# The packed up weights of a quantised FFN turned by the DMA queue instead of the tensor engine

**Profile.** How to read it: one execution, slowest core, us unless ns; L and a number is a source line. 1 busy time by engine, 2 the same in 40 slices (tenths; PEclk the granted TensorE clock), 3 DMA queues, 4 the chain that set the end, 5 groups by cost and what they waited for, 6 DMA issues and landing times.

```text
span 1274.6 us, 19564 instructions
## 1 busy us (share of the span) xinstructions
PE 1231.6 (97%) x6527; PEld 667.3 (52%) x6622; DVE 906.4 (71%) x1511; ACT 405.0 (32%) x588; POOL 337.1 (26%) x318
## 2 busy tenths in 40 slices
PE   2799999999999999999999999999999999999998
PEld 0677777777764444444444444444444444444443
DVE  7688888889977566666656666665566666656665
ACT  3344554445623222222222222222222222222221
POOL 1233444335512122111222221112122111222220
PEclk9899999999999999999999999999999999999999
DMA  3589999999942323333223233332223233223324
GB/s 104 177 251 293 290 290 296 278 285 303 317 161 73 70 69 72 70 80 88 64 64 72 68 74 78 81 74 64 68 68 75 69 80 87 64 64 72 72 62 105
DMA packets 141001, 162.26 MB, mean 127 GB/s; under 512 B 104796, under 2 KB 105006, under 8 KB 139694
## 3 DMA queue, kind: packets, MB, share of 16 engines
q1 hardware_dynamic: 140974, 161.92, 46.5%
HBM read 113.31 MB, written 25.49 MB: 109 GB/s over the span
## 4 chain that ended last, share of the span: by engine, by line
PE 91%; DVE 5%; DMA 2%; issue 1%; SPq 1%; ACT 0%; ACTq 0%; DVEq 0%
PE bank L1068 46%; PE bank L1082 21%; PE bank L849 18%; PE bank L866 2%; PE bank L835 2%; PE bank L1085 1%; DMA chunk<-in_x 1%; PE bank L1095 0%; DVE tail L789 0%; DVE tail L795 0%; DVE tail L799 0%; PE bank L871 0%; DVE chunk L1135 0%; DMA chunk<-k_rev 0%; DVE chunk L1125 0%
## 5 line engine op out<-in xcount | busy, mean ns | idle before, releaser
L1068 PE MATMUL bank<-wgu,rows 128*128 128x512 bf16 (+1 forms) x3009 | 596.9, 356 | 3.3
L1068 PEld LDWEIGHTS bank<-wgu,rows 128*128 128x128 bf16 x3072 | 291.3, 98 | 308.5 <-issue 6.8
L1125 DVE SCALAR_TENSOR_TENSOR chunk<-bank,sx_all,wide 128x512 f32<-128x512 f32 (+1 forms) x288 | 198.5, 708 | 251.0 <-PE bank L1068 251.0
L1229 POOL TENSOR_TENSOR w_int<-chunk,rounder 128x512 bf16<-128x512 f32 x186 | 174.5, 952 | 688.7 <-ACT chunk L1205 686.0
L1199 ACT ACTIVATE chunk<-chunk 128x512 f32<-128x512 f32 x192 | 112.3, 585 | 589.5 <-DVE chunk L1125 589.5
L1082 PE MATMUL bank<-wd,tail 128*128 128x512 bf16 x1271 | 284.3, 379 | 1.6
L849 PE MATMUL bank<-chunk 128*128 128x512 f32 (+7 forms) x1024 | 265.7, 413 | 1.1 <-DMA chunk<-k_rev 0.7
L849 PEld LDWEIGHTS bank<-chunk 128*128 128x128 f32 x1024 | 177.0, 191 | 88.1 <-issue 56.7
L1082 PEld LDWEIGHTS bank<-wd,tail 128*128 128x128 bf16 x1302 | 126.9, 98 | 146.3
L634 POOL TENSOR_TENSOR w_int<-wide,rounder 128x1024 bf16<-128x1024 f32 (+1 forms) x68 | 135.4, 2000 | 207.1 <-ACT wide L666 157.7
L1205 ACT ACTIVATE chunk<-chunk,h_inv 128x512 f32<-128x512 f32 x192 | 118.4, 665 | 80.5 <-DVE h_inv L1146 80.5
(11 more groups left out here) (136 smaller groups left out, 571.6 us busy)
## 6 DMA issues: line engine op xcount, KB each, us to landing
chunk<-k_rev SPq DMA_DIRECT2D x64, 512.0 KB, 7.0
tail<-in_x SPq DMA_DIRECT2D x62, 256.0 KB, 3.8
out_x<-tail SPq DMA_DIRECT2D x62, 256.0 KB, 3.2
wide<-in_L_ffn_w_gate SPq DMA_DIRECT2D x22, 512.0 KB, 6.5
wide<-in_L_ffn_w_up SPq DMA_DIRECT2D x22, 512.0 KB, 8.6
wide<-in_L_ffn_w_down SPq DMA_DIRECT2D x8, 1376.0 KB, 8.5
chunk<-in_x SPq DMA_DIRECT2D x34, 256.0 KB, 6.7
rows<-in_x SPq DMA_DIRECT2D x32, 256.0 KB, 6.4
```

Source lines behind the costliest of these rows:

```text
L1068: last = pe.matmul(bank[:, 0:n], xq[:, par, c, :], wgu[:, NC - 1 - c, first + cols.start:first + cols.stop], start=(c == 0), stop=(c == NC ...
L1125: dve.scalar_tensor_tensor(out=buf[j % 2][:, 0:n], in0=bank[:, 0:n], scalar=sx, in1=s[:, cols], op0=ALU.mult, op1=ALU.mult).then_inc(gu_sc ...
L1229: pool.tensor_tensor(h_int[:, piece(j)], h[:, par, piece(j)], rounder[:].to_broadcast([P, n]), ALU.subtract).then_inc(h_int_ready, 1)
```

**Old kernel.**

| what | value |
|---|---|
| median of 3 runs | 1277.08 us |
| profiled execution | 1276.4 us, span 1274.6 us |
| granted TensorE clock, mean | 0.997 of full speed |
| busy share of the span: PE, DVE, ACT, POOL | 97%, 71%, 32%, 26% |
| chain that ended last | PE 91%, DVE 5%, DMA 2%, issue 1%, SPq 1% |
| 160 to 200 us: PE, DVE, ACT, POOL busy of 40.00 us | 40.00, 33.85, 20.82, 17.47 us |
| 160 to 200 us: DMA share, GB/s | 1.01, 294 |
| 320 to 360 us (down weights): DMA share, GB/s | 0.91, 293 |
| TensorE turns of weight tiles (L866) | 528 matmul records, 39.3 us |

**Reference program.**

```python
def fake_quant(t, axis):
    s = jnp.max(jnp.abs(t), axis=axis, keepdims=True) / QMAX
    s = jnp.maximum(s, 1e-08)
    q = jnp.clip(jnp.round(t / s), -QMAX - 1.0, QMAX) * s
    return t + jax.lax.stop_gradient(q - t)

def qlinear(x, w):
    return jnp.einsum('bsh,oh->bso', fake_quant(x, axis=-1), fake_quant(w, axis=1))
...
y = jnp.fft.irfft(uf * kf[None], n=n)[..., :Lq]
y = (y + u * D[:, None]) * mask[:, None, :]
...
h = _silu(qlinear(y, w_gate)) * qlinear(y, w_up)
return x + qlinear(h, w_down)
```

**Modification.** The up half of each converted weight tile is no longer turned by TensorE and copied by ScalarE: SyncE issues one DMA transpose of 128 x 1024 bf16 (256 KB) from `w_int` straight into `wgu`, in its queue just ahead of the load of a later up tile. The gate half and the down weights keep the TensorE turn. The waits on `w_turned` and `w_placed` are counted anew, `w_moved` guards the up half of `w_int`, and SyncE's loop over this stage is unrolled.

```diff
--- before.py
+++ after.py
@@ -457,6 +457,7 @@
     w_inv_ready = sem("w_inv_ready")
     w_rounded = sem("w_rounded")
     w_int_ready = sem("w_int_ready")
+    w_moved = sem("w_moved")
     w_turned = sem("w_turned")
     w_placed = sem("w_placed")
     s_turned = sem("s_turned")
@@ -503,6 +504,10 @@
     def turn_cols(k):
 
         return slice(k * L, min(FC * P, (k + 1) * L))
+
+    def turns(i, k):
+
+        return i if gate_stage(i) else BATCHES * i + (GU_ITERS - BATCHES * DOWN_FIRST) + k
 
     def pieces(i, k):
 
@@ -538,6 +543,10 @@
             sp.dma_start(w_f32[:, slot(par, u)], (w_gate, w_up)[u][bass.ds(row_of(i), P), :]).then_inc(
                 w_loaded[2 * par + u], 16)
 
+        def move_up(i):
+            first = F + row_of(i)
+            sp.dma_start_transpose(wgu[:, :, first:first + P], w_int[:, L:2 * L]).then_inc(w_moved, 16)
+
         def load_down(i, par):
             sp.dma_start(w_f32[:, down_half(par)],
                          w_down[bass.ds((i - DOWN_FIRST) * P, P), :]).then_inc(down_loaded[down_slot(par)], 16)
@@ -559,8 +568,10 @@
 
                 sp.wait_ge(conv_done, 2 * i + 1)
                 load_t(i + 2, par, 0)
+            if gate_stage(i):
+                sp.wait_ge(w_int_ready, pieces(i, 1) + 1)
+                move_up(i)
             if gate_stage(i) and has(i, GU_ITERS - 2):
-                sp.wait_ge(w_int_ready, pieces(i, 1) + 1)
                 load_gu(i + 2, par, 1)
             if isinstance(i, int) and GU_ITERS - 2 <= i < GU_ITERS:
 
@@ -610,13 +621,18 @@
                              s_rows[0:DOWN_TILES, :]).then_inc(s_stored, 16)
                 sp.wait_ge(s_stored, 80)
 
-        run(sp, body, lambda: store_scales(0))
+        for i in range(DOWN_FIRST):
+            body(i, i % 2)
+        store_scales(0)
+        sp.wait_ge(w_moved, 16 * GU_ITERS)
+        for i in range(DOWN_FIRST, TILES):
+            body(i, i % 2)
         sp.wait_ge(xq_stored, 16 * TILES)
         sp.wait_ge(rows_loaded, 32)
         sp.wait_ge(scales_loaded, 32)
 
     def on_gpsimd(pool):
-        def unround(i, par, k, turned):
+        def unround(i, par, k):
 
 
             if gate_stage(i):
@@ -626,27 +642,36 @@
                 pool.wait_ge(w_rounded, i + GU_UNITS - DOWN_FIRST + 1)
                 cols = down_cols(k)
                 src, out = w_f32[:, down_half(par)][:, cols], w_int[:, cols]
-            if turned is not None:
-                pool.wait_ge(w_turned, turned)
+            if gate_stage(i):
+                if not isinstance(i, int) or i >= 1:
+                    if k == 1:
+                        pool.wait_ge(w_moved, 16 * i)
+                    else:
+                        pool.wait_ge(w_turned, i)
+            elif isinstance(i, int) and i == DOWN_FIRST and k < 2:
+                pool.wait_ge(w_moved, 16 * GU_ITERS)
+                pool.wait_ge(w_turned, GU_ITERS)
+            else:
+                pool.wait_ge(w_turned, turns(i, 0) if k == 2 else turns(i - 1, k) + 1)
             if not gate_stage(i) and k == BATCHES - 1:
                 pool.tensor_tensor(w_int[:, F:FC * P], w_f32[:, down_half(par)][:, F - (FC * P - F):F],
                                    rounder[:].to_broadcast([P, FC * P - F]), ALU.subtract)
             pool.tensor_tensor(out, src, rounder[:].to_broadcast([P, out.shape[1]]),
                                ALU.subtract).then_inc(w_int_ready, 1)
 
-        unround(0, 0, 0, None)
+        unround(0, 0, 0)
 
         def body(i, par):
             if gate_stage(i):
-                unround(i, par, 1, pieces(i, 1) - 1 if not isinstance(i, int) or i >= 1 else None)
-            elif down_stage(i):
-                unround(i, par, 2, pieces(i, 0))
-            if not gate_stage(i) and has(i, WEIGHT_ITERS - 1):
-                unround(i + 1, 1 - par, 0, pieces(i, 0) + 1 if down_stage(i) else GU_UNITS)
-            if gate_stage(i) and has(i, GU_ITERS - 1):
-                unround(i + 1, 1 - par, 0, pieces(i, 0) + 1)
-            if not gate_stage(i) and has(i, WEIGHT_ITERS - 1):
-                unround(i + 1, 1 - par, 1, pieces(i, 1) + 1 if down_stage(i) else GU_UNITS)
+                unround(i, par, 1)
+                if has(i, GU_ITERS - 1):
+                    unround(i + 1, 1 - par, 0)
+            else:
+                if down_stage(i):
+                    unround(i, par, 2)
+                if has(i, WEIGHT_ITERS - 1):
+                    unround(i + 1, 1 - par, 0)
+                    unround(i + 1, 1 - par, 1)
 
         run(pool, body)
 
@@ -676,10 +701,12 @@
 
             if isinstance(i, int) and i == 0 and k == 0:
                 act.wait_ge(k_stored, 80)
-            act.wait_ge(w_turned, pieces(i, k) + 1)
+            act.wait_ge(w_turned, turns(i, k) + 1)
             if gate_stage(i):
-                dst = wgu[:, :, bass.ds(row_of(i) + k * F, P)]
-                act.activation(dst, ps_w[k][:], ACT.Copy).then_inc(w_placed, 1)
+                if isinstance(i, int) and i == GU_ITERS - 1:
+                    act.wait_ge(w_placed, i)
+                dst = wgu[:, :, bass.ds(row_of(i), P)]
+                act.activation(dst, ps_w[par][:], ACT.Copy).then_inc(w_placed, 1)
                 return
             bank = ps_w[(BATCHES * down_slot(par) + k) % 2]
             cols = bass.ds((i - DOWN_FIRST) * P, P)
@@ -693,12 +720,6 @@
         round_gu(0, 0, 1)
 
         def body(i, par):
-            if gate_stage(i):
-
-                if not isinstance(i, int) or i >= 1:
-                    place_w(i - 1, 1 - par, 1)
-            elif isinstance(i, int) and i == GU_ITERS:
-                place_w(i - 1, 1 - par, 1)
             if has(i, TILES - 1):
                 take_u(i + 1, 1 - par, 0)
                 take_u(i + 1, 1 - par, 1)
@@ -852,13 +873,13 @@
 
         def turn_w(i, par, k):
 
-            m = pieces(i, k)
-            pe.wait_ge(w_int_ready, m + 1)
+            m = turns(i, k)
+            pe.wait_ge(w_int_ready, pieces(i, k) + 1)
             if not isinstance(i, int) or m >= 2:
 
                 pe.wait_ge(w_placed, m - 1)
             if gate_stage(i):
-                bank, start, stop = ps_w[k], k * L, (k + 1) * L
+                bank, start, stop = ps_w[par], 0, L
             else:
                 cols = turn_cols(k)
                 bank, start, stop = ps_w[(BATCHES * down_slot(par) + k) % 2], cols.start, cols.stop
@@ -895,9 +916,12 @@
                     await_x(i + 1, 1 - par)
                     for k in range(2):
                         turn_x(1 - par, k)
-                if gate_stage(i) or down_stage(i):
-                    turn_w(i, par, hh if gate_stage(i) else 2 * hh)
-                    if hh == 0 and not gate_stage(i):
+                if gate_stage(i):
+                    if hh == 0:
+                        turn_w(i, par, 0)
+                elif down_stage(i):
+                    turn_w(i, par, 2 * hh)
+                    if hh == 0:
                         turn_w(i, par, 1)
                 if not isinstance(i, int) or i >= 1:
                     if hh == 0:
@@ -918,7 +942,7 @@
 
     return dict(sync=on_sync, vector=on_vector, gpsimd=on_gpsimd, scalar=on_scalar, tensor=on_tensor,
                 w_int=w_int, conv_done=conv_done, y_masked=y_masked, w_placed=w_placed, rows_loaded=rows_loaded, scales_loaded=scales_loaded,
-                w_pieces=GU_UNITS + BATCHES * DOWN_TILES)
+                w_pieces=GU_ITERS + BATCHES * DOWN_TILES)
 
 
 def tile_slots(rows, chunks):
```

**Predicted.** It took the DMA queue, seemingly as full as TensorE, to bound the gate/up tiles: 22 x 1.4 = 31 us more (1308 us), about two thirds of it, 22 us, likeliest, giving 1299 us, range 1264 to 1313.

**After the run.** About level: a run takes 0.19% less time than it did.

The changed kernel takes 1273.74 us, the median of 20 runs (1271.74 to 1276.45); beside it the kernel before takes 1275.6 us (20 runs, 1273.29 to 1281.63). The ratio is 0.9981, 95% interval 0.9973 to 0.9989: faster by 0.19% (the medians lie 1.9 us apart), where 22 us more than before were forecast.

A forecast was written before the change was run, and what follows sets the result against it.

The forecast's parts named there:

- the queue's full price: Gate/up tiles: if the DMA queue cannot be compressed, 1.4 us more per tile, 31 us in all, kernel near 1308 us.
- TensorE's saving: 22 gate/up tiles: eight turns per tile leave TensorE, about 0.55 us each tile, 12 us in all if TensorE alone sets pace.
- The queue cannot take 256 KB more per tile: DMA queue, packets at 100.6% of 40 us: each added transpose costs an estimated 1.4 us, a tile takes about 11.3 us.
- the 206 ns that a packet lasted: Packet time from the earlier stretch, used to price large packets at 17.6 us, leaving 13.9 us for 22 later-stage transposes.
- The two thirds that were taken of the 31 us: Likeliest case: packets may be squeezed together and absorb part of the 31 us, so 22 us appear.
- The up load, issued behind the transpose, lands late first: Gate/up tiles: the up-weight load just behind the transpose lands late first; then VectorE and at last TensorE wait for it.
- The way it gave to the other side: DMA engines have spare room, packet times only stretch to fill the tile; TensorE's saving stands, 1265 us; faster given 0.22.

**Why the prediction was wrong.**

The forecast was 1299 us, slower; the kernel became 0.19% faster (1275.6 to 1273.74 us). The main cause of the outcome: taking eight turns per tile from TensorE did shorten its work, from 9.88 to 9.44 us a tile, but VectorE became the limit at about 9.7 us, because one of its instructions, the rounding of the convolved tile to bf16, was held 0.8 us by GpSimd's conversion of weights in most tiles. With GpSimd's conversions cut in two, and nothing else altered, the changed kernel takes 1269.48 us (0.9941 of the kernel before) and its tiles 9.44 us; the same cut in the kernel before gives 0.9995. The time lies inside the stated range of 1264 to 1313 us only because that reached from TensorE's full saving to the queue's full price.

- **TensorE's saving, given as 0.55 us a tile or 12 us in all.** Right in kind and somewhat too large: 9.88 - 9.44 = 0.44 us, 9.7 us for 22 tiles. Of that, 3.7 us were seen in the changed kernel's 22 tiles.
- **The queue cannot take 256 KB more per tile, and 22 of 31 us appear.** This step failed. It took the 206 ns that a packet lasted in a queue at 100.6% for a fixed amount of work. The queue went to 322 GB/s at 106.2% with the transposes, and to 343 GB/s at 105.7% once the tiles got shorter. A share near 100% did not mean that the engines were full, and the trace before showed it: from 319 to 350 us the same queue moved 317 GB/s at a share of 1.00, against 294 GB/s in the stretch that was read. The two thirds that were taken of the 31 us had no row behind them. The Trainium skill, Perfetto Trace Analysis, section Identifying the Most-Contended Engine, says that the occupancy of DMA engines is misleading and bytes against the HBM rate are to be used; these rates bear that out. With the transposes left out of the changed kernel its time was 1274.81 us (0.9983 of the kernel before against 0.9981 with them): no price of the forecast size is there. What they cost once VectorE is no longer the limit, no run shows.
- **The up load, issued behind the transpose, lands late first, then VectorE and TensorE wait.** It landed 7.4 us after its issue instead of 8.7. The wait did come, but small: VectorE waited for an up load four times, 3.8 us in all, and not once in the trace of the kernel before. With that load cut to half its bytes the changed kernel took 1273.92 us.
- **The way it gave to the other side: the queue has spare room, TensorE's saving stands, 1265 us.** Its first half was right, its conclusion not. What was missing was a look at the engine next in line. VectorE was busy 33.85 of 40 us before (37.69 after), and per tile it had about 1.1 us of idle time, ahead of the mask that waits for the second convolution. Taking 0.44 us of that should have been harmless.

Why it was not is read from the timelines; that the loss goes when the conversions are cut in two is what a run shows. GpSimd's conversion of a gate tile and VectorE's rounding step both follow from one VectorE instruction, the reciprocal of the weight scale (at 182.88 us in one tile of the trace after). The conversion starts 1.43 us behind it, through ScalarE, the rounding step 2.35 us behind it if VectorE does not idle in between. So it falls 0.92 us into a conversion of 1.90 us, is held until that ends, and takes 1.51 instead of 0.70 us. That takes up the idle time which alone would move the rounding step later and out of the conversion's way: the delay keeps itself up. At 9.88 us a tile there was enough idle time to drift out of it: in the kernel before, the rounding step takes 1.5 to 1.6 us in tiles at 80 to 100 us and 0.69 to 0.76 us from 120 to 230 us; held again at 239 us (2.35 us), it is back at 0.69 us three tiles later, by way of 1.42 and 1.14 us. At 9.44 us there is not, and in the changed kernel 19 of the 22 rounding steps that start at 67 to 273 us take 1.4 us or more. The Trainium skill, SBUF — State Buffer, section SBUF: two separate sides, describes the shared port pair of VectorE and GpSimd as an exclusive lock which the first to start holds for its whole instruction. The traces agree in both directions: the rounding step ends 0.53 us behind the conversion's end, and a half conversion that starts 0.07 us behind a rounding step takes 1.52 instead of 1.04 us.

What stays open: with the conversions cut in two, the changed kernel's 22 tiles take 211.72 us, 4 us above 22 x 9.44 us, mostly in three tiles of 10.0 to 11.2 us. In each of the three TensorE waits for x (2.8 us in all); in the longest, a load of x took 10.4 us to land against 7.7 us at the median. Such tiles are there without the transposes and with halved up loads too; what makes those loads late was not found. No run leaves out the transposes with the conversions cut, so a part of the 4 us may be theirs.

**What to carry to other kernels.**

Before work is taken from the limiting engine, write down the next engine's round per tile, with its idle time and what that idle time keeps apart: the gain ends where that round begins, and two instructions that were apart may then meet. Where VectorE and GpSimd meet, shorter GpSimd instructions bound the wait, here for a gain of 0.4%. A DMA share of 100% with nothing waiting on DMA need not be a full queue; ask whether a consumer waits, and what rate other slices of the same queue reach.

**What the runs showed of the hardware.**

- The queue's rate followed demand: 294, 322 and 343 GB/s over 40 us, at packet shares of 100.6%, 106.2% and 105.7%; with half the up loads it was 293 GB/s at 106.4%. Here the share went over 100% and said little of the room left.
- A DMA transpose of 128 x 1024 bf16 between loads lands after 7.8 us at the median (6.2 to 8.8 us over 22), and its issue holds SyncE for 1.24 to 3.03 us, 1.51 us at the median. GpSimd waited 63.1 us in all for these landings; with the transposes left out the kernel was not faster.
- VectorE's rounding step of 0.70 us and GpSimd's conversion (1.90 us, or 1.04 us for a half) did not run side by side: the one that started later took longer by most of the time for which the other still ran. A step that met 0.98 us of a conversion took 0.81 us more (1.51 us), a half conversion that met 0.62 us of a step took 0.48 us more (1.52 us). VectorE's scaling ahead of the rounding step (1.21 us) was not lengthened with 0.8 us of the same conversion beside it.
